# Two graph layers on one core: another order of loads and stores on the sync queue, and of two ScalarE copies, in the last stage

### What is the reference?

```python
def _L0_gnn_ref(x, edge_index, W_l, b_l, W_r):
    x_l = x @ W_l.T + b_l
    agg = segment_sum(x_l[src], dst, num_segments=6250)
    deg = segment_sum(ones, dst, num_segments=6250)
    return agg / maximum(deg, 1.0)[:, None] + x @ W_r.T

def _L1_gnn_ref(h, edge_index, W_self, b_self, W_neigh, b_neigh, ln_gamma, ln_beta):
    src, dst = edge_index[0], edge_index[1]
    msg = h[dst] @ W_neigh.T + b_neigh
    neigh = segment_sum(msg, src, num_segments=n)
    deg = maximum(segment_sum(ones, src, num_segments=n), 1.0)
    out = relu(h @ W_self.T + b_self + neigh / deg[:, None])
    x = h + out
    mean, var = ...
    return (x - mean) * rsqrt(var + 1e-5) * ln_gamma + ln_beta

edge_index = stack([src, dst])
x = _layernorm(x + _L0_gnn_ref(x, edge_index, ...))
x = _layernorm(x + _L1_gnn_ref(x, edge_index, ...))
```

### What does the change do?

On the sync queue, the load of tile j+2's own rows stood ahead of the store of tile j; now it stands behind it. On ScalarE, `mean1_of` (sum times 1/degree, which waits for VectorE's degree) now stands ahead of `own_turned` (the copy of the transposed own rows out of PSUM).

```diff
             far_load(0, 0)
             far_load(1, 1)
-            with sp.Fori(1, (T - 1) // 2) as c:
+            far_store(0)
+            far_load(2, 0)
+            with sp.Fori(1, (T - 3) // 2) as c:
                 for r in range(2):
-                    far_load(2 * c + r, r)
-                    far_store(2 * c - 2 + r)
+                    far_store(2 * c - 1 + r)
+                    far_load(2 * c + 1 + r, (1 + r) % 2)
+            far_store(T - 4)
+            far_load(T - 2, (T - 2) % 2)
+            far_store(T - 3)
             far_load(T - 1, (T - 1) % 2)
-            far_store(T - 3)
             far_store(T - 2)
             far_store(T - 1)
             sp.wait_ge(s_st1, 16 * T)
@@ -1757,8 +1761,8 @@
             def half(i, r, front=None, back=None, more=True):
 
                 if front is not None:
+                    mean1_of(front, r)
                     own_turned(front)
-                    mean1_of(front, r)
                     mean_turned(front)
```

### Where does the old version spend its time?

The page is one execution under the profiler, slowest core; times in us unless marked ns, Lnnn a source line. Parts: engine busy times, 40 slices in busy tenths (PEclk is TensorE's granted clock), DMA queues, the critical chain, the costliest instruction groups (busy, mean ns, idle before and its releaser), DMA issues.

```text
span 2741.2 us, 53188 instructions
## 1 busy us (share of the span) xinstructions
PE 2272.9 (83%) x9900; PEld 1002.0 (37%) x9900; DVE 2190.5 (80%) x5204; ACT 1403.3 (51%) x3569; POOL 1818.5 (66%) x1938
## 2 busy tenths in 40 slices
PE   3389889999999999999888777888888888888885
PEld 1023334444444444444434323333333333333332
DVE  5889988888999898988589767777777777777774
ACT  6300066666666666665234535555555555555552
POOL 2566777777777777777111177777777777777772
PEclk8579999999999999999899979898999999999998
DMA  9766778787777777787446677878777777777785
GB/s 299 202 171 187 237 224 237 229 235 229 229 234 229 227 234 230 229 236 231 144 150 173 210 219 231 231 230 233 230 230 230 228 230 229 228 231 230 225 218 102
DMA packets 211934, 600.32 MB, mean 219 GB/s; under 512 B 35752, under 2 KB 36582, under 8 KB 211876
## 3 DMA queue, kind: packets, MB, share of 16 engines
q0 software_dynamic: 144800, 476.45, 61.5%
q1 hardware_dynamic: 66596, 121.95, 13.8%
q10 hardware_dynamic: 480, 1.28, 0.2%
HBM read 535.25 MB, written 64.28 MB: 219 GB/s over the span
## 4 chain that ended last, share of the span: by engine, by line
PE 38%; DMA 22%; DVE 16%; issue 14%; DVEq 5%; POOL 3%; ACT 1%; POOLq 0%; SPq 0%; ACTq 0%
PE ps L1274 36%; DMA rows<-table,idx_ring 13%; DMA flat<-table,idx_ring 6%; DVE acc L1000 2%; DVE where L1013 2%; DVE acc L1074 2%; DVE onehot L987 2%; DVEq L994 2%; DMA table<-rows 2%; POOL rows L558 2%; POOL rows L542 1%; DVEq L1074 1%; DVE flat L1238 1%; DMA table<-w_ab 1%; DVE flat L1240 1%
## 5 line engine op out<-in xcount | busy, mean ns | idle before, releaser
L542 POOL DMA_INDIRECT rows<-table,idx_ring x928 | 907.9, 978 | 315.7 <-issue 196.1
L1274 PE MATMUL ps<-rows,onehot 128*128 128x512 f16 (+1 forms) x3378 | 724.8, 329 | 196.9 <-DVE acc L1000 76.8
L1274 PE MATMUL ps<-w_ab,flat 128*128 128x512 f32 x1568 | 832.2, 631 | 6.4 <-ACT flat L1733 6.3
L1074 DVE TENSOR_TENSOR acc<-acc,ps 128x513 f32 x882 | 606.2, 687 | 277.4 <-PE ps L1274 168.7
L558 POOL DMA_INDIRECT rows<-table,idx_ring x590 | 568.9, 964 | 196.9 <-issue 121.3
L1274 PEld LDWEIGHTS ps<-rows,onehot 128*128 128x128 bf16 x3378 | 312.9, 101 | 633.6 <-issue 206.9
L1631 ACT ACTIVATE spot<-iota_node,flat 128x128 f16<-128x128 f16 x832 | 340.0, 479 | 241.1 <-DVE flat L853 241.1
L1274 PE MATMUL ps<-where,put 128*128 128x442 bf16 x1664 | 435.4, 351 | 29.1 <-DVE where L1013 28.4
L1013 DVE TENSOR_SCALAR where<-iota_chunk,cw_ring 128x884 bf16<-128x884 f16 x832 | 424.2, 519 | 6.9
L1000 DVE TENSOR_TENSOR acc<-acc,ps 128x513 f32 x464 | 317.4, 684 | 79.5 <-PE ps L1274 40.7
L1643 ACT ACTIVATE put<-spot,flat 128x128 f16<-128x128 f16 x832 | 265.8, 390 | 160.1 <-PE ps L1274 148.4
(11 more groups left out here) (234 smaller groups left out, 1932.8 us busy)
## 6 DMA issues: line engine op xcount, KB each, us to landing
rows<-table,idx_ring POOLq DMA_INDIRECT x1518, 3.8
table<-rows SPq DMA_DIRECT2D x77, 257.0 KB, 3.5
xr_scratch<-edges SPq DMA_DIRECT2D x49, 256.0 KB
rows<-xr_scratch SPq DMA_DIRECT2D x49, 256.0 KB, 3.3
h_scratch<-rows SPq DMA_DIRECT2D x49, 256.0 KB, 2.0
edges<-in_x SPq DMA_DIRECT2D x48, 256.0 KB, 4.7
out<-edges SPq DMA_DIRECT2D x48, 256.0 KB
acc<-in_x SPq DMA_DIRECT2D x6, 1792.0 KB, 17.9
```

The source lines that it names most:

```text
L542: nc.gpsimd.indirect_dma_start(out=rows[:, k % GB, :], out_offset=None, in_=tables[layer][:, :], in_offset=bass.IndirectOffsetOnAxis(ap=id ...
L1074: V.tensor_tensor(tile_acc, tile_acc, part, ALU.add).then_inc(s_acc, 1)
L1274: return nc.tensor.matmul(*args, skip_group_check=True, **kw)
```

### How long did it take before?

| | before |
|---|---|
| median of 3 runs | 2741.39 us (2730.35 to 2742.96) |
| profiled execution | 2742.96 us, span 2741.2 us |
| busy share PE / DVE / ACT / POOL | 83% / 80% / 51% / 66% |
| mean granted TensorE clock | 0.932 |
| loads of `own1` (256 KB), from issue to landing | 3.9 us and 4.3 us, median of each buffer |
| gathers of the last stage, from issue to landing | 4.0 us median |

### What was expected?

The prediction took the last stage to be bound by GpSimd issuing gathers, 22.9 us per tile. It put 0 us in the steady part and 3 to 5 us in the tail: 2741 + 4 = 2745 us, range 2732 to 2785 us.

### Faster or slower?

The edit cost 0.61% of the run time.

| | before | after |
|---|---|---|
| median of 6 runs each | 2739.72 us (2730.35 to 2745.09) | 2754.09 us (2752.34 to 2757.79) |
| ratio, 95% interval | | 1.0061 [1.0039, 1.0085] |
| profiled execution, span | 2741.2 us | 2759.7 us |
| mean granted TensorE clock | 0.932 | 0.915 |
| load of the own rows, issue to landing (`zeros` / `g_loc`) | 3.9 / 4.3 us | 6.1 / 6.0 us |

The kernel became 14 us slower. The ratios compare fast executions alone: further down, where a copy of constants was added, one slow execution of 2781.61 us is left out, and with it the median there would be 2765.18 us in place of 2759.42 us. A ratio is an estimate with its interval, and not the quotient of the two medians. Lines have moved: L1278 is the helper of the matmuls, L455 still the load, L1473 the transpose of the own rows, L1737 `own_turned`, L1731 `mean1_of`, L1759 `result`.

The account below looks back on a forecast made before the run.

Parts of the forecast that it names:

- neither delay should reach GpSimd: 0 us in the steady part: Last stage: the later load and later eviction are hidden by TensorE's idle time and gathers landed or in flight, costing 0 us.
- 18 x 1.27 = 22.9 us: Last stage: time of one tile of 18 chunks, with GpSimd setting the pace by issuing gathers.
- a shift of 0.7 us: ScalarE, last stage: the mean goes ahead of the eviction, so TensorE waits about 0.7 us more per tile for its product.
- TensorE's 4 us of idle time per tile: Last stage: TensorE's 4 us idle per tile was taken to keep both delays from reaching GpSimd.
- just in time: Sync queue: the load, issued roughly 8.8 us later, lands in 5 to 6 us, with 6.6 us left before TensorE wants it.
- The strongest way to a slower end: Loop through transpose, sums, result, store and load exceeds 22.9 us; landings of 7 to 8 us give about 2790 us.
- The tail: End of the last stage, no gathers to hide behind: later eviction and later last load together cost 3 to 5 us.

### Why the time fell inside the predicted range, and the reason was wrong

**Outcome.** The forecast was 2745 us (2732 to 2785 us), 4 us slower, with 0.66 for less than 0.5% of difference. Measured were 2754.09 us after 2739.72 us before, ratio 1.0061 [1.0039, 1.0085]. The direction held, the size was over three times the forecast, and "slower by over 0.5%" had been given only 0.27. That the time lies inside the range is luck: the range was wide for the sake of a late load, while the cause was another, and the two parts of the change partly cancelled (the ScalarE order alone took 2779.2 us).

**The step that failed: "neither delay should reach GpSimd: 0 us in the steady part".** In the profiled executions a tile took 22.93 us before and 23.22 us after; 43 tiles make 12.7 us, most of the loss. That GpSimd paced the last stage at 18 x 1.27 = 22.9 us was right for the kernel before. What I did not do was to add up the loop that runs beside it from tile to tile: spread of the inner norm on ScalarE, one-hots, eviction of the transposed rows, products and sums on TensorE, VectorE's norm sums, next spread. With the mean in it this loop takes 22.1 us when TensorE's clock is up and 23.9 us when it is low (measured in two parts of one execution, below), so a shift of 0.7 us could not be set against TensorE's 4 us of idle time per tile: idle time of an engine is not slack of the loop. And the prediction had no term for the clock.

**The main cause: the mean ahead of the eviction.** With ScalarE's two copies exchanged and the sync queue as before, the kernel took 2779.2 us, ratio 1.0120 [1.0090, 1.0149], and 23.92 us per tile. One round of the loop in its chain, of 23.4 us (the next took 24.6 us), has these pieces:

```profile
2117.99 0.70 ACT flat L1727
2118.70 0.49 ACT flat L1733
2119.23 4.66 PE ps L1274 x10
```

L1727 is the mean, 0.7 us that the eviction L1733 now waits for; from the spread to the eviction it is 3.8 us where it was 3.2 us. A copy of constants of 0.6 us put ahead of the eviction in the kernel before, the mean left behind it, brought the time to 2759.42 us (ratio 1.0059 [1.0027, 1.0091]) and the profiled execution to 23.88 us per tile; two of its ten executions cost nothing. So ScalarE's time in the loop is enough for such a loss, without the mean's wait for the degree; that it explains the whole of the mean's cost is not shown.

The same loop holds in the kernel after. In 39 of 43 tiles its distance from one eviction to the next was 19.2 to 19.4 us plus the stretch from the eviction's end to the transposes of the mean, 2.9 to 5.4 us, in which TensorE never idled; in the mean these make 23.2 us. With the mean put back behind the eviction and the late load kept, the kernel took 2746.41 us, so the new order of the copies is worth some 8 of the 14 us there by the medians.

**The larger part of it is TensorE's clock.** 0.7 us alone would be no 1.0 us per tile (22.93 to 23.92 us). With ScalarE's order alone, while TensorE waits for the later eviction it is busy 1.4 of 4 us, and after that the granted clock was 0.50, the 1.2 GHz level, while the ten matmuls behind the eviction ran: 4.66 us, where with the change complete the same ten take 2.97 us in the tiles whose clock is up:

```profile
2065.86 2.97 PE ps L1278 x10
```

The Trainium skill, "TensorE: Matmul & The Clock Gate", Part 1 (The HAM clock gate), says that the gate follows how busy the array has been and knows 1.2 and 2.4 GHz; the 0.50 and 1.00 of this trace agree with it. Two things show what the clock does. With seven products of constants put where TensorE waited, ScalarE's new order cost nothing, 2740.81 us, ratio 0.9986 [0.9971, 1.0000], 22.89 us per tile. And in a kernel with ScalarE's new order in which TensorE started the transposes of the own rows later, one execution ran in part at either level under the same instructions (stretch; busy PE, PEld, DVE, ACT, POOL; granted clock, DMA share, GB/s):

```profile
1824.00:2301.00 477.00, 403.35 (x1559) 173.08 (x1560) 345.10 (x800) 251.34 (x619) 354.25 (x366) 0.86 0.78 223
2347.00:2612.00 265.00, 219.72 (x935) 98.44 (x936) 205.76 (x481) 150.90 (x372) 201.30 (x210) 0.96 0.80 232
```

In the 20 tiles of the first line (clock 0.86) the stretch of the ten products took 4.6 to 4.8 us and a tile 23.9 us; in the 12 of the second (0.96) 2.9 us and 22.1 us. So with the mean in it the loop fits under GpSimd's 22.9 us at the full clock and not at the low one. Before, the low clock seldom met these products: their stretch took over 4.2 us in 6 of 43 tiles and 3.4 us in the mean, against all 43 and 4.7 us with ScalarE's order alone. Without the mean the loop at the low clock would be about 23.3 us (an estimate, 23.9 - 0.6 us), so it is the low clock in every tile that makes the loss. It came with the later eviction: in all 43 tiles of the profiled executions with the mean or the plain copy ahead, and in 20 of 43 where the transposes were held back too.

**The late load: about the right size, wrong role.** I had the load of the own rows 8.8 us later and landing in 5 to 6 us "just in time". It landed in 6.1 us, and TensorE waited for it in 38 tiles: in one 11.1 us, in the others 2.5 us each, so it was not in time. The strongest way to a slower end that I named was a loop through result, store and load. It can be seen in the chain of the kernel after: the transposes of 2086.04 us and of 2109.89 us are 23.85 us apart along it.

```profile
2086.04 1.11 PE ps L1473 x4
2087.15 6.27 PE ps L1278 x19
...
2101.45 0.81 ACT edges L1759
...
2103.62 6.23 DMA g_loc<-h_scratch
2109.89 1.11 PE ps L1473 x4
```

Yet the sync queue's order alone gave 2746.41 us and a ratio of 1.0021 [1.0000, 1.0041]: by itself it takes no more than 0.4%, and nothing in the steady part of the profiled execution (2740.48 us, 22.79 us per tile). On top of ScalarE's order it even gave back about 25 us of 39 (2779.2 to 2754.09 us). A likely reason, not shown by itself, is where TensorE idles. In the kernel after it idles ahead of the transposes, for the load:

```profile
2082.00:2084.00 2.00, 0.00 (x0) 0.00 (x0) 1.40 (x5) 1.45 (x5) 1.57 (x2) 1.00 0.93 326
2084.00:2086.00 2.00, 0.00 (x0) 0.00 (x0) 1.01 (x5) 1.91 (x6) 1.51 (x2) 0.63 0.84 293
2086.00:2088.00 2.00, 1.96 (x8) 1.33 (x9) 0.12 (x1) 1.65 (x3) 1.39 (x3) 0.50 0.82 222
2088.00:2090.00 2.00, 2.00 (x9) 0.92 (x6) 1.68 (x3) 0.00 (x0) 1.70 (x2) 0.50 0.70 210
2090.00:2092.00 2.00, 2.00 (x6) 0.61 (x6) 1.54 (x4) 0.00 (x0) 1.43 (x2) 0.66 0.60 169
2092.00:2094.00 2.00, 2.00 (x13) 1.06 (x12) 1.64 (x4) 0.04 (x1) 1.65 (x2) 1.00 0.75 224
```

The clock (third number from the end) falls between 2084 and 2086 us, during the wait, and is up again at 2092 us, so that the low stretch is spent in part outside the products of the loop; their stretch took over 4.2 us in 18 of 43 tiles, not in all. A plain wait in the same place, with early loads and ScalarE's new order, had a like effect: 2751.56 us, ratio 1.0036 [1.0003, 1.0068], though 20 of its tiles in a row kept the low clock in the products all the same. Where the load waited for the result but stood ahead of the store, so that TensorE waited 17 us in all for it and not 103 us, the time went back up to 2773.39 us (ratio 1.0097 [1.0059, 1.0135]).

**The tail.** Forecast 3 to 5 us. In the profiled executions the stretch from the 46th eviction to the 49th took 64.5 us before and 65.9 us after, 68.0 us with the sync queue's order alone and 64.3 us with ScalarE's order alone; single executions, so this can't be split further.

**What stays open.** In the kernel after both loops are there, the one with the load and the one with the mean; making the result earlier gave 2751.15 us, ratio 1.0031 [1.0012, 1.0050], which overlaps that of the change. How much of the 14 us the late load brings by itself (0 to 0.4%) is not settled, nor what makes one execution stay at the low clock in these products and another not, nor the 4.4 us that the profiled executions differ ahead of the third eviction.

### What carries over to other kernels?

Where one engine paces a pipeline, add up every loop that goes from one tile to the next over the other engines, and compare it with the pace: its slack is that difference, not the idle share of any engine; take the loop's TensorE part at both levels of the granted clock. When an instruction is moved ahead of another on an in-order engine, ask who waits for the one that is now second. And where two changes come together, time each alone: here the part that looked harmless cost 1.2%, and the one that looked dangerous gave half of it back.

### What did the hardware show?

- More idle time of TensorE in another place made the kernel faster. With 58 us of waits for the eviction in the stage, in front of the products, the kernel took 2779.2 us; with an added 62 us of waits ahead of the transposes and 28 us left for the eviction it took 2751.56 us. In the two places shown the granted clock was low for some 3 to 7 us after a stretch of little work, and ten matmuls took 4.66 us in place of 2.97 us.
- One and the same instruction stream ran 20 tiles in a row at 23.9 us each (clock 0.86) and later 12 in a row at 22.1 us (clock 0.96).
- Seven products of 512 columns whose result nobody reads made the kernel 38 us faster (2779.2 to 2740.81 us).
- A load of 256 KB issued 1.2 us behind a store of 256 KB landed in 6.1 and 6.0 us (medians of the two buffers), against 3.9 and 4.3 us with the two apart, and 4.4 and 4.6 us where the load was as late but stood ahead of the store. The Trainium skill, "DMA: Bandwidth & Descriptors" ("Issuing engines are not separate DMA queues"), says that DMAs started by the scalar, sync or gpsimd engine run on the same 16 DMA engines and interleave; the trace fits it in that they were 93% and 84% busy, at 326 and 293 GB/s, in the two slices of 2 us ahead of one such landing (2086 us), against 78% over the stretch from 2000 to 2600 us. That the sharing is what makes the landing longer was not tested.
- Executions of one kernel can scatter widely here: 2738 to 2782 us with the plain copy ahead of the eviction, 2735 to 2743 us with the products of constants.
